# Three rounds of a graph network on one core: teams of unequal size in ascending degree, and the residual input fetched between the rounds

## The chip, the cores and the metric

The kernel runs on one core of a Trainium2 chip. The metric is the device time of one execution in microseconds (us); before the change it is 5835.7 us, the median of three runs (5834.8 to 5836.16). The engines of the core work side by side and wait for each other by semaphores: PE (TensorE, matrix products and transposes), DVE (VectorE), ACT (ScalarE), POOL (GpSimd, here the engine that issues gathers and scatters by index) and SP (SyncE, here the issuer of plain transfers).

## The reference, cut to what matters

There are 6250 nodes with 128 features `x` and, with both directions and self loops, 106250 edges. First three rounds of a mixture-of-experts graph network, added to `x` and normalised; then two graph attention layers, added and normalised again. The edge lists used by the two parts are the same.

```python
h = x @ W_in + b_in
for l in range(3):
    agg = segment_sum(h[src], dst) / deg
    logits = concatenate([h, agg]) @ router_W[l] + router_b[l]
    vals, idx = top_k(logits, 2)
    gate_dense = zeros.at[rows, idx].set(softmax(vals))
    weak = relu(einsum('nh,ehf->nef', agg, weak_W[l]) + weak_b[l])
    sh = relu(einsum('nh,ehf->nef', agg, strong_W1[l]) + strong_b1[l])
    strong = einsum('nef,efh->neh', sh, strong_W2[l]) + strong_b2[l]
    moe = einsum('ne,neh->nh', gate_dense, concatenate([weak, strong]))
    h = h + sigmoid(h @ conf_W[l] + conf_b[l]) * moe
x = layernorm(x + h @ W_out + b_out)
x = layernorm(x + gat2(elu(gat1(x))))      # 4 heads of 32, then 1 head of 128
```

## The kernel before

**Tiling.** Nodes are sorted by degree and cut into 49 groups of 128, one node per partition, so that the nodes of a group have nearly the same number of neighbours. `rank_i` (DVE, in the prelude) sets at which place each group is worked on: place g = 12 (row + 1) mod 49, which mixes large and small groups. A slot is one gather by index on POOL (L591): for every node of a group the hidden row (256 values) of one neighbour. A group takes as many slots as its largest degree needs; the 49 groups have 8 to 34 slots, 798 together, 800 with filling.

**A round.** POOL gathers slot after slot into a ring of 32, in 8 units of four (`SLOTS`), and waits at the third slot of each unit for `ring_free`; SP brings the slot lists, and tells DVE (`arrived`) which units have landed. DVE sums the units of a group (`aggregate`, L865 to L905: L884 the first unit, L890 the middle ones, L894 the last, L901 the sum over slots, L905 the division by the degree into `agg4`). Four groups are a team (`TEAM`); there are twelve teams of four and one of one. The first write of a team into `agg4` waits for `tr_ready`, that is for PE's transposes of the team before. For a team PE transposes (L1655), routes (L1665), and multiplies with four strong experts in two layers (L1681, L1706) and four weak ones (L1693); ACT applies relu and scales with the gates; DVE ranks the logits and makes the gates (L944 to L976), and adds weak (L934, L938) and strong (L925) outputs to `h_res`. ACT stores each finished team into the table of the next round, and POOL waits for all of these stores (`table_done`) before the next round's first gather.

**Order of the work.** It is written out for each engine. In DVE's `step` for team q, four calls of `gather_next` read the groups of team q+1 between the ranking and the additions of team q. At the start of a round PE first takes the own half of the logits for all 49 groups (`own_turn`, `own_logits`), then waits for the weights of the round (`s_wts`), which SP loads after it has told of the first 32 slots. In the third round PE also projects each finished team (`project`) and POOL, after its last neighbour gather, gathers the 49 groups of `x` (L628) into the free ring; `residual` adds them to the projection on DVE.

**Attention.** Two layers gather rows of 136 values in units of 8 slots (`GSLOTS`). DVE finishes seven groups at a time (`finish`, `GBATCH`), PE and ACT make the second layer's table from each such batch, and `table_done` again holds the second layer's first gather.

## Time and profile before

| what | us |
|---|---|
| median of three runs | 5835.7 (5834.8 to 5836.16) |
| the profiled execution | 5835.72 |
| its span | 5834.1 |
| busy in the span: PE | 3208.5 (55%) |
| busy in the span: DVE | 3415.1 (59%) |
| busy in the span: ACT | 1202.4 (21%) |
| busy in the span: POOL | 4160.2 (71%) |
| neighbour gathers of the three rounds (2400) | 305.66 to 3557.53 |
| gathers of `x` (49) | 3566.49 to 3629.54 |
| gathers of the two attention layers (800 each) | 3700.95 to 4712.55, 4742.70 to 5759.21 |
| scatters to `out` (49) | 5760.46 to 5823.63 |

The profile is that of one execution, with times counted from the start of its span. A row of a timeline has the start, the duration, the engine, the line, the operation with its tiles (written <- read), how many alike follow each other, and in brackets how long the engine had been idle and what ended that. "<-issue" is an idle time that the profile has no releaser for. The names of tiles are those of the memory: `x_res` in the rows can stand for `agg4` and for other buffers that share its place. Shares of the whole span mix stages with different limits, so the stages are read apart.

### The profile page before, as it was taken

How to read it: one execution, taken by the hardware profiler on the slowest of the kernel's cores; microseconds unless marked ns; L12 is line 12 of the kernel's file. 1: busy time of each engine (PE TensorE's matmuls, PEld its weight loads, DVE VectorE, ACT ScalarE, POOL GpSimd, SP SyncE). 2: the span in 40 equal slices, each digit the busy share in tenths (PEclk: the TensorE clock that was granted, in tenths of full speed). 3: DMA queues.
4: the chain of work that ended last, by engine and by line, in shares of the span. 5: the costliest groups of instructions: out<-in, count | busy, mean ns of one | idle time of the engine just before them, and what ended most of it. 6: DMA issues, size and time to landing. Idle time of an engine off the chain costs nothing.

```text
span 5834.1 us, 59520 instructions
## 1 busy us (share of the span) xinstructions
PE 3208.5 (55%) x11848; PEld 2036.6 (35%) x11995; DVE 3415.1 (59%) x6741; ACT 1202.4 (21%) x2737; POOL 4160.2 (71%) x4323
## 2 busy tenths in 40 slices
PE   4088889999879899989899999200000000000000
PEld 3065555557545555565565566200000000000000
DVE  3246666773556676546566665555565556566563
ACT  1022323333223233323333333200000000000000
POOL 7777777772777777557777766477777767777777
PEclk8579999998889999979999999655555555555555
DMA  4244444441443333233333332223222222222221
GB/s 106 79 141 107 112 112 110 108 109 49 143 109 111 108 110 110 80 113 105 101 104 99 102 95 66 56 59 59 59 59 59 59 46 55 55 56 55 55 56 50
DMA packets 249575, 500.72 MB, mean 86 GB/s; under 512 B 104203, under 2 KB 133444, under 8 KB 249050
## 3 DMA queue, kind: packets, MB, share of 16 engines
q0 software_dynamic: 176592, 446.04, 29.6%
q1 hardware_dynamic: 56234, 33.56, 2.2%
q10 hardware_dynamic: 16608, 19.67, 1.0%
q14 instruction: 105, 0.86, 0.0%
q8 instruction: 36, 0.59, 0.0%
HBM read 464.21 MB, written 34.76 MB: 86 GB/s over the span
## 4 chain that ended last, share of the span: by engine, by line
POOL 24%; PE 21%; issue 16%; DVE 15%; DVEq 13%; DMA 6%; ACT 2%; SPq 1%; ACTq 0%; POOLq 0%
POOL ring L591 21%; PE ps_w1a L1681 4%; PE ps_w1b L1681 4%; PE ps_gate L1706 3%; DMA ring<-gat_tab,stage 3%; DVE ps_wide L1139 3%; PE ps_wide L1706 3%; PE ps_weak_a L1693 2%; DMA ring<-hidden_tab,stage 2%; PE ps_weak_b L1693 2%; DVE ps_wide L934 2%; DVEq L887 2%; DVEq L1171 2%; DVEq L1181 1%; DVEq L1184 1%
## 5 line engine op out<-in xcount | busy, mean ns | idle before, releaser
L591 POOL DMA_INDIRECT ring<-hidden_tab,stage x2400 | 2307.6, 962 | 955.0 <-issue 888.9
L591 POOL DMA_INDIRECT ring<-gat_tab,stage x1600 | 1539.9, 962 | 589.8 <-issue 545.8
L890 DVE TENSOR_TENSOR ps_wide<-ps_wide,ring 128x1024 f32<-128x1024 f32 x450 | 557.7, 1239 | 208.9 <-SPq L418 125.5
L1681 PE MATMUL ps_w1a<-agg_team_t,wbuf 128*128 128x512 f32 (+1 forms) x1248 | 562.3, 573 | 7.3 <-ACT strong L1347 5.9
L1706 PE MATMUL ps_gate<-wbuf,strong 128*128 128x256 f32 x2400 | 559.9, 379 | 0.0
L1681 PE MATMUL ps_w1b<-agg_team_t,wbuf 128*128 128x512 f32 (+1 forms) x1248 | 556.0, 568 | 0.0
L1810 PE MATMUL ps_w1a<-ident,agg_team_t 128*128 128x128 f32 x28 | 7.8, 434 | 995.7 <-DVE agg_team_t L1217 995.7
L1706 PE MATMUL ps_wide<-wbuf,strong 128*128 128x256 f32 x2304 | 537.2, 379 | 0.0
L1706 PEld LDWEIGHTS ps_gate<-wbuf,strong 128*128 128x128 f32 x2400 | 432.6, 190 | 111.2 <-issue 47.7
L1499 ACT ACTIVATE ps_gate<-shifted 128x36 f32<-128x36 f32 x296 | 60.4, 204 | 1859.9 <-DVEq L1128 1846.7
L1706 PEld LDWEIGHTS ps_wide<-wbuf,strong 128*128 128x128 f32 x2304 | 415.3, 190 | 78.5
L1145 DVE TENSOR_REDUCE h_res<-ps_wide 128x1188 f32 (+1 forms) x296 | 410.9, 1388 | 0.1
L934 DVE TENSOR_REDUCE ps_wide<-weak 128x256 f32<-128x1024 f32 x147 | 285.0, 1939 | 184.6 <-ACT weak L1368 168.1
L1139 DVE TENSOR_TENSOR ps_wide<-ring,ps_gate 128x1056 f32<-128x1056 f32 x296 | 372.9, 1260 | 0.0
L1347 ACT ACTIVATE strong<-ps_w1a,b_t 128x512 f32<-128x512 f32 (+1 forms) x312 | 206.9, 663 | 745.1 <-PE ps_w1a L1681 745.1
L1810 PEld LDWEIGHTS ps_w1a<-ident,agg_team_t 128*128 128x128 f32 x28 | 5.0, 217 | 997.8 <-DVE agg_team_t L1217 997.8
L894 DVE SCALAR_TENSOR_TENSOR ps_wide<-ring,before_cut,ps_wide 128x256 f32<-128x256 f32 x588 | 246.6, 485 | 174.7 <-SPq L418 134.9
L1693 PE MATMUL ps_weak_a<-wbuf,agg_team_t 128*128 128x512 f32 x588 | 288.1, 614 | 105.8 <-ACT weak L1368 94.5
L1681 PEld LDWEIGHTS ps_w1a<-agg_team_t,wbuf 128*128 128x128 f32 x1248 | 229.8, 191 | 306.6 <-issue 296.5
L1681 PEld LDWEIGHTS ps_w1b<-agg_team_t,wbuf 128*128 128x128 f32 x1248 | 231.5, 190 | 275.5 <-issue 275.5
L1111 DVE TENSOR_TENSOR score<-ring,h_res 128x32 f32 (+1 forms) x296 | 57.0, 192 | 436.2 <-SPq L422 380.9
L1693 PE MATMUL ps_weak_b<-wbuf,agg_team_t 128*128 128x512 f32 x588 | 277.5, 594 | 0.0
(352 smaller groups left out, 4467.4 us busy)
## 6 DMA issues: line engine op xcount, KB each, us to landing
ring<-hidden_tab,stage POOLq DMA_INDIRECT x2400, 2.8
ring<-gat_tab,stage POOLq DMA_INDIRECT x1600, 2.5
hidden_tab<-h_res ACTq DMA_DIRECT2D x24, 512.0 KB, 3.0
hidden_tab<-h_res SPq DMA_DIRECT2D x12, 512.0 KB, 8.7
wbuf<-in_L_gnn_strong_W SPq DMA_DIRECT2D x6, 1024.0 KB, 10.0
wbuf<-in_L_gnn_strong_W SPq DMA_DIRECT2D x12, 512.0 KB, 13.8
gat_tab<-h_res ACTq DMA_DIRECT2D x7, 476.0 KB, 3.7
gat_tab<-h_res ACTq DMA_DIRECT2D x12, 272.0 KB, 2.4
```

What stands on the lines that cost most here:

```text
L591: return pool.indirect_dma_start(out=ring[:, b, 0:width], out_offset=None, in_=table, in_offset=bass.IndirectOffsetOnAxis(ap=stage[:, half ...
L887: dve.drain()
L890: nc.vector.tensor_tensor(wide_s, wide_s, rows(u), ALU.add).then_inc(ring_free, 1)
L894: nc.vector.scalar_tensor_tensor(wide_s[:, b, :], slot(last, b), before_cut[:, bass.ds(g + 1, 1), b:b + 1].rearrange("p a s -> p (a s)"), ...
L934: nc.vector.tensor_reduce(wide[:, 0:H], weak[j % 2][:].rearrange("p e n -> p n e"), AX.X, ALU.add)\
L1139: last = nc.vector.tensor_tensor(terms[:, 0:GSLOTS, :, :], rows_of(unit)[:, :, 0:HEADS * HC].rearrange("p s (h c) -> p s h c", c=HC), p[:, ...
L1145: nc.vector.tensor_reduce(sums(g), terms.rearrange("p s h c -> p (h c) s"), AX.X, ALU.add)
L1171: dve.drain()
L1347: nc.scalar.activation(strong[s % 2][:, c, 0:size * P], ps_w1[c % 2][:, 0:size * P], ACT.Relu, bias=b1_t[:, k:k + 1]).then_inc(relu_ready, 1)
L1681: last = mm(ps_w1[c % 2][:, 0:size * P], w1_w[:, k, s, c * P:(c + 1) * P], agg_team_t[:, k, 0:size * P], start=k == 0, stop=k == 1)
L1693: last = mm(ps_weak[x][:], agg_team_t[:, k, j * P:(j + 1) * P], wk_w[:, k, x * 512:(x + 1) * 512], start=False, stop=k == 1)
L1706: last = mm(o, strong[s % 2][:, c, j * P:(j + 1) * P], w2_w[:, c, s, :], start=False, stop=c == 3)
```

## The change

- Groups are worked on in ascending degree: place g = 48 - row instead of the mixed order.
- Teams have the sizes 1, 3, ten times 4, 2, 2, 1 (`SIZES`); the loops of all engines run over team 3 to 10, the others are written out. Slots per team are 8, 29, 46, 51, 55, 58, 62, 65, 68, 72, 76, 82, 44, 48, 34; before they were 44, 62, 79, 69, 62, 75, 60, 61, 75, 56, 59, 74, 22.
- The router multiplies with each group's aggregate as the stationary operand and gives 9 columns per group directly, with the bias by a product with a row of ones; before it gave 9 rows, which ACT copied and PE turned. ACT takes the logits before the first relu.
- In steps 11 to 14 DVE ranks, makes the gates and adds the first weak output before it reads the next team's first group (`rank_first`).
- `x` is gathered after the first round's neighbours (20 groups) and the second's (29), into the ring; SP stores it to `x_tab` at the start of the following round, and POOL waits for that (`x_stored`) at the eighth slot of each pair of ring fills. In the third round ACT loads four groups at a time back into `x_team` at the end of steps 2 to 12, and DVE makes their residual in steps 3 to 13; five groups come late, by SP.
- The normalised rows are written straight into `x_res`, and the copy of all of it is dropped.
- Attention batches are six of 7, then 5 and 2.

```diff
-STRIDE = 12
 BATCH = 4
 GBATCH = 7
-GBATCHES = GROUPS // GBATCH
+GSIZES = (GBATCH,) * 6 + (5, 2)
+GBATCHES = len(GSIZES)
+GFIRST = tuple(sum(GSIZES[:b]) for b in range(GBATCHES + 1))
 CHUNKS = H // (GSLOTS * HEADS)
 PLAIN, LAST, FIRST = 5, 6, 7
 TEAM = 4
-TEAMS = GROUPS // TEAM
-BATCHES = TEAMS + 1
-STORES = 2 * BATCHES + BATCHES
+SIZES = (1, 3) + (TEAM,) * 10 + (2, 2, 1)
+TURNS = len(SIZES)
+FIRST_OF = tuple(sum(SIZES[:t]) for t in range(TURNS + 1))
+LOOP = (3, 11)
+X_FROM = (RING * HP - GROUPS * IN) // HP
+X_PIECES = ((0, 8), (8, 20), (20, 32), (32, 44), (44, 49))
+BATCHES = -(-GROUPS // BATCH)
+STORES = 2 * TURNS + BATCHES
 SROWS = 64
...
+                if r in (1, 2):
+                    for a, b in (X_PIECES[0:2], X_PIECES[2:])[r - 1]:
+                        if a == 0:
+                            sp.wait_ge(ggathered[GUNITS - 1], 16 * GSLOTS)
+                        else:
+                            sp.wait_ge(x_landed[(a - GSLOTS) // (3 * BATCH)], 16 * (b - a))
+                        sp.dma_start(x_tab[:, a:b, :], x_ring[:, a:b, :]).then_inc(x_stored, 16)
+                if r == LAYERS:
+                    sp.wait_ge(ring_free, bodies * (UNITS * LAYERS) + UNITS)
+                    sp.dma_start(x_ring[:, EARLY:GROUPS, :], x_tab[:, EARLY:GROUPS, :]).then_inc(x_late, 16)
...
+                        if r in (1, 2) and half == 0 and b == X_FROM:
+                            pool.wait_ge(x_stored, 16 * (2, len(X_PIECES))[r - 1])
+                            pool.sem_inc(half_begun, 1)
...
-                if r == LAYERS:
-                    pool.wait_ge(x_kept, 1)
...
-                if r == LAYERS - 1:
-                    pool.wait_ge(ring_free, bodies * (UNITS * LAYERS) + UNITS)
+                if r < 2:
+                    pool.wait_ge(ring_free, bodies * (UNITS * (r + 1)) + UNITS)
                     pool.sem_inc(half_begun, 1)
-                    pool.wait_ge(agg_ready, LAYERS * BATCHES)
-                    for g in range(GROUPS):
+                    for g in (range(0, 20), range(20, GROUPS))[r]:
                         pool.indirect_dma_start(out=x_ring[:, g, :], out_offset=None, in_=x,
                                                 in_offset=bass.IndirectOffsetOnAxis(ap=perm[:, g, 0:1], axis=0))\
-                            .then_inc(ggathered[GUNITS - 1] if g < GSLOTS else x_landed[(g - GSLOTS) // (3 * TEAM)], 16)
+                            .then_inc(ggathered[GUNITS - 1] if g < GSLOTS else x_landed[(g - GSLOTS) // (3 * BATCH)], 16)
                 if r < LAYERS - 1:
-                    pool.wait_ge(table_done, 16 * BATCHES * (r + 1))
...
-            nc.vector.tensor_scalar(rank_i[:, 0, :], rank_i[:, 0, :], 1.0, float(STRIDE), ALU.add, ALU.mult)
+            nc.vector.tensor_scalar(rank_i[:, 0, :], rank_i[:, 0, :], -1.0, float(GROUPS - 1), ALU.mult, ALU.add)
...
+                def step(q, t, rank_first=False):
+
+                    size, before, after = SIZES[t], SIZES[t - 1] if t else 0, SIZES[t + 1] if t + 1 < TURNS else 0
+                    g = q * TEAM + (FIRST_OF[t] - t * TEAM)
...
-                    def between():
-                        if r == LAYERS - 1 and spare:
-                            residual(spare.pop(0))
-
-                    spare = list(meanwhile)
-                    gather_next(0)
-                    if after == 1:
-                        fill_up(r)
-                    if tail:
-                        add_strong(r, q - 1, NS - 1, TEAM)
-                    rank_experts(r, q, size)
+                    def tile(j):
+                        return (FIRST_OF[t] + j + r * GROUPS) % 2
+
+                    if not rank_first:
+                        gather_next(0)
+                    if t:
+                        add_strong(r, q - 1, NS - 1, before, q * TEAM + (FIRST_OF[t - 1] - t * TEAM))
+                    rank_experts(r, q, size, g)
                     weigh_experts(r, q, size)
-                    add_weak(r, q, 0, size)
+                    add_weak(r, g, 0, tile(0))
+                    if rank_first:
+                        gather_next(0)
+                        if t == TURNS - 2:
+                            fill_up(r)
                     for s in range(1, NS):
+                        if s == 2 and r == LAYERS - 1 and LOOP[0] <= t < TURNS - 1:
+                            residual(q - LOOP[0], (q - LOOP[0]) * BATCH, x_team, BATCH)
                         gather_next(s)
-                        between()
-                        add_strong(r, q, s - 1, size)
-                        between()
+                        add_strong(r, q, s - 1, size, g)
                         if s < size:
                             dve.drain()
-                            add_weak(r, q, s, size)
-
-                for j in range(TEAM):
-                    done = aggregate(r, 0, j)
+                            add_weak(r, g, s, tile(s))
+
+                for j in range(SIZES[0]):
+                    done = aggregate(r, 0, j, j)
                 done.then_inc(agg_ready, 1)
-                step(0, TEAM, TEAM, False)
-                with dve.Fori(1, TEAMS - 1) as q:
-                    step(q, TEAM, TEAM)
-                step(TEAMS - 1, TEAM, 1, meanwhile=range(0, 6))
-                step(TEAMS, 1, 0, meanwhile=range(6, TEAMS))
+                for t in range(LOOP[0]):
+                    step(t, t)
+                with dve.Fori(LOOP[0], LOOP[1]) as q:
+                    step(q, LOOP[0])
+                for t in range(LOOP[1], TURNS):
+                    step(t, t, True)
                 if r == LAYERS - 1:
                     variances(0, EARLY)
-                add_strong(r, TEAMS, NS - 1, 1)
+                add_strong(r, TURNS - 1, NS - 1, 1, GROUPS - 1)
 
 
...
-            def router(r, q, size):
-
-                n = q + r * BATCHES
-                lg = ps_weak[0][0:NE + 1, 0:size * P]
-                w(pe, weak_copied, n * 8)
+            def router(r, q, size, g):
+
+                n = q + r * TURNS
+                w(pe, weak_copied, (g + r * GROUPS) * 2)
                 for k in range(2):
                     pe.wait_ge(tr_copied, n * 2 + (k + 1))
-                    last = mm(lg, rt_w[:, r, 2 + k, :], agg_team_t[:, k, 0:size * P], start=k == 0, stop=k == 1)
-                last.then_inc(lgT_ready, 1)
-
-            def turn_logits(r, q, size):
-
-                pe.wait_ge(lgT_copied, q + (r * BATCHES + 1))
+                mm(ps_weak[1][:, 0:size * 16], ones_row[:], rt_bias[0:1, r, 0:size, :].rearrange("a j e -> a (j e)"), start=True, stop=False)
                 for j in range(size):
-                    last = mm(ps_weak[1][:, j * 16:j * 16 + NE + 1], logit_t[:, j * P:(j + 1) * P], ident[0:NE + 1, 0:NE + 1], start=True, stop=True)
+                    for k in range(2):
+                        last = mm(ps_weak[1][:, j * 16:j * 16 + NE + 1], agg_team_t[:, k, j * P:(j + 1) * P], rt_w[:, r, 2 + k, :],
+                                  start=False, stop=j == size - 1 and k == 1)
                 last.then_inc(logits_ready, 1)
 
...
-                    logits_t(r, q, size)
+                    logits(r, q, size)
                     relu(r, q, size, 0)
-                    logits(r, q, size)
...
+                    if r == LAYERS - 1 and 2 <= t < TURNS - 2:
+                        w(act, x_used, q - 2)
+                        act.dma_start(x_team, x_tab[:, bass.ds((q - 2) * BATCH, BATCH), :]).then_inc(x_back, 16)
 
                 if r == 0:
                     act.wait_ge(s_long, 1)
                     act.wait_ge(s_dummy, 16 * (LAYERS + 5))
+                if r == LAYERS - 1:
+                    act.wait_ge(x_stored, 16 * len(X_PIECES))
```

POOL between the first and the second round, before. `ring<-hidden_tab0` is a neighbour gather of the first round, `hidden_tab1` one of the second.

```order
L591 DMA ring<-hidden_tab0,stage 128x257 [waits ring_free]
L591 DMA ring<-hidden_tab0,stage 128x257
L620 ISA
L620 COMPARE_AND_BRANCH
L617 UNCONDITIONAL_BRANCH [waits table_done]
L617 ISA
L591 DMA ring<-hidden_tab1,stage 128x256 [waits staged0]
L591 DMA ring<-hidden_tab1,stage 128x256
L600 ISA
```

The same place after:

```order
L650 DMA ring<-in_x,perm 128x128 [waits ring_free]
L650 DMA ring<-in_x,perm 128x128 x19
L640 UNCONDITIONAL_BRANCH [waits table_done]
L640 ISA
L613 DMA ring<-hidden_tab1,stage 128x256 [waits staged0]
L613 DMA ring<-hidden_tab1,stage 128x256
L625 ISA
L613 DMA ring<-hidden_tab1,stage 128x256 [waits ring_free]
L613 DMA ring<-hidden_tab1,stage 128x256 x3
L625 REGISTER_ALU
L613 DMA ring<-hidden_tab1,stage 128x256 [waits ring_free]
L613 DMA ring<-hidden_tab1,stage 128x256 [waits x_stored]
```

Twenty gathers of `x` now stand between the last neighbour gather and the wait for the table, and the eighth gather of the next round waits for `x_stored`.

DVE in the step of the last team of four, before: the end of the reading of the following group (L898 to L905), the filling units (L909), then the last strong addition and the ranking (L944).

```order
L898 SCALAR_TENSOR_TENSOR ps_wide<-h_res,self_on,ps_wide 128x256
L901 TENSOR_REDUCE part<-ps_wide 128x256
L905 TENSOR_SCALAR x_res<-part,rdeg 128x256 [waits tr_ready]
L909 UNCONDITIONAL_BRANCH
L909 ISA
L862 ISA [waits arrived]
L862 ISA
L862 COPY spots<-ring 128x4
L909 ISA
L909 COMPARE_AND_BRANCH
L925 TENSOR_TENSOR h_res<-h_res,scaled_d 128x1024 [waits mo_copied]
L944 TENSOR_TENSOR logit<-logit,x_res 128x36 [waits logits_copied]
```

The step of the last team of four after: the gates end (L987), the weak output is added (L946, L949), and then the reading of the next team begins (L895, L878).

```order
L987 TENSOR_TENSOR gates<-gate_ab 128x32
L946 TENSOR_REDUCE ps_wide<-weak0 128x256 [waits weak_copied]
L949 TENSOR_TENSOR h_res<-h_res,ps_wide 128x256
L329 TENSOR_LOAD unit_at
L329 ISA x2
L330 TENSOR_LOAD unit_at
L330 ISA x2
L895 TENSOR_SCALAR from_cur<-before_cut 128x4
L897 REGISTER_ALU
L878 ISA [waits arrived]
L878 ISA
L878 COPY spots<-ring 128x4
```

The reading of the next group has moved behind the ranking, the wait for the gates and the wait for `weak_copied`.

## Rows read from the trace of the kernel before

**Rows 1.** the page: groups (busy, mean ns of one), DMA issues (us to landing).

```profile
L591 POOL DMA_INDIRECT ring<-hidden_tab,stage x2400 | 2307.6, 962 | 955.0 <-issue 888.9
...
wbuf<-in_L_gnn_strong_W SPq DMA_DIRECT2D x12, 512.0 KB, 13.8
gat_tab<-h_res ACTq DMA_DIRECT2D x7, 476.0 KB, 3.7
```

**Rows 2.** line L591 by itself, second round: first to last start, waits (us, times).

```profile
L591 POOL DMA_INDIRECT ring<-hidden_tab,stage x800: 942/946/1958, 1418.8 to 2433.2; - x160
...
  DVE ps_wide L884: 8.0, 14
  DVE ps_wide L890: 6.4, 21
```

**Rows 3.** timeline of POOL (start, length, [idle before]): first gather of each round.

```profile
305.66 0.94 POOL L591 DMA_INDIRECT ring<-hidden_tab,stage  x1 [9.78 <-issue]
...
1418.78 0.95 POOL L591 DMA_INDIRECT ring<-hidden_tab,stage  x1 [90.94 <-issue]
...
2523.91 0.94 POOL L591 DMA_INDIRECT ring<-hidden_tab,stage  x1 [89.73 <-issue]
```

**Rows 4.** timelines of PE and DVE, last team of the second round.

```profile
2495.24 0.27 PE L1655 MATMUL ps_w1a<-ident,x_res 128*128 128x128 f32 x1
...
2511.76 0.42 DVE L938 TENSOR_TENSOR h_res<-h_res,ps_wide 128x256 f32<-128x256 f32 x1
...
2520.62 0.43 DVE L925 TENSOR_TENSOR h_res<-h_res,scaled_d 128x256 f32<-128x256 f32 x1 [2.31 <-ACT scaled_d L1356]
```

**Rows 5.** timeline of PE, starts of neighbouring teams, second and third round.

```profile
2012.43 0.60 PE L1655 MATMUL ps_w1a<-ident,x_res 128*128 128x128 f32 x4
...
2089.36 0.60 PE L1655 MATMUL ps_w1a<-ident,x_res 128*128 128x128 f32 x4
...
3124.61 0.60 PE L1655 MATMUL ps_w1a<-ident,x_res 128*128 128x128 f32 x4
...
3206.63 0.60 PE L1655 MATMUL ps_w1a<-ident,x_res 128*128 128x128 f32 x4
```

**Rows 6.** timelines of DVE and PE, one team of the third round.

```profile
2851.85 0.17 DVE L879 TENSOR_SCALAR from_cur<-before_cut 128x4 f32 x1 [0.99 <-issue]
...
2861.42 0.35 DVE L905 TENSOR_SCALAR x_res<-part,rdeg 128x256 f32<-128x256 f32 x1 [0.16 <-issue]
...
2868.71 0.60 PE L1655 MATMUL ps_w1a<-ident,x_res 128*128 128x128 f32 x4
...
2891.91 0.23 DVE L961 TENSOR_SCALAR gate_n<-ex 128x8 f32<-128x8 f32 x1 [9.02 <-ACT ex L1338]
...
2897.72 0.42 DVE L938 TENSOR_TENSOR h_res<-h_res,ps_wide 128x256 f32 x1 [0.19 <-issue]
```

**Rows 7.** timeline of POOL in the third round.

```profile
3095.96 0.95 POOL L591 DMA_INDIRECT ring<-hidden_tab,stage  x1 [0.30 <-issue]
...
3157.97 0.94 POOL L591 DMA_INDIRECT ring<-hidden_tab,stage  x1 [6.73 <-DVE ps_wide L884]
```

**Rows 8.** timeline of SP, second round: issue of the last weights.

```profile
1462.94 9.69 SPq L448 DMA_DIRECT2D wbuf<-in_L_gnn_strong_W  x4
```

**Rows 9.** timeline of PE, first team of the second round.

```profile
1487.55 1.09 PE L1655 MATMUL ps_w1a<-ident,x_res 128*128 128x128 f32 x4 [15.40 <-DVE x_res L905]
```

**Rows 10.** timelines of POOL and DVE, end of the third round.

```profile
3566.49 1.55 POOL L628 DMA_INDIRECT ring<-in_x,perm  x1 [8.02 <-DVE x_res L905]
...
3629.54 0.94 POOL L628 DMA_INDIRECT ring<-in_x,perm  x1 [0.30 <-issue]
...
3658.51 0.43 DVE L925 TENSOR_TENSOR h_res<-h_res,scaled_d 128x256 f32<-128x256 f32 x1 [0.20 <-ACT scaled_d L1356]
```

**Rows 11.** timelines of DVE and POOL between the attention layers.

```profile
4724.62 0.20 DVE L1199 TENSOR_SCALAR strong<-h_res 128x28 f32<-128x28 f32 x1
...
4742.70 1.26 POOL L591 DMA_INDIRECT ring<-gat_tab,stage  x1 [29.21 <-issue]
```

More of the change, by code:

```diff
@@ L71 @@
 EARLY_X = 6
-EARLY = (TEAMS - 1) * TEAM
+EARLY = FIRST_OF[TURNS - 3]
+LATE = GROUPS - EARLY
 LOWEST = -1.5e38
@@ L1627, in own_turn @@
                 else:
-                    pe.wait_ge(h_done, (r - 1) * BATCHES + q + 1)
+                    pe.wait_ge(h_done, (r - 1) * TURNS + sum(first < q * BATCH + size for first in FIRST_OF[:TURNS]))
                 for k in range(2):
@@ L1730, in _, with step @@
             for r in range(LAYERS):
-                def step(q, size, after, tail=True):
-                    projects = tail and r == LAYERS - 1
-                    if tail:
-                        second(r, q - 1, TEAM, NS - 1)
+                def step(q, t):
+                    size, before = SIZES[t], SIZES[t - 1] if t else 0
+                    g = q * TEAM + (FIRST_OF[t] - t * TEAM)
+                    projects = t and r == LAYERS - 1
+                    if t:
+                        second(r, q - 1, before, NS - 1)
                     turn_agg(r, q, size)
-                    router(r, q, size)
+                    router(r, q, size, g)
                     strong_first(r, q, size, 0)
-                    turn_logits(r, q, size)
-                    weak_experts(r, q, size, 0)
+                    weak_experts(r, q, g, 0)
                     for s in range(1, NS):
```

372 lines of the change are left out of this document (189 added, 183 removed).

## The prediction

> **What bounds the kernel now.** The profiled execution took 5835.72 us, 5834.1 of them span; the median of the three runs is 5835.7, so the sum is made against that and nothing is scaled. I read the page's table of groups first: the neighbour gathers (L591 on POOL) lead it [rows 1]. Then I took line L591 of the second round by itself: 800 gathers, 1014.4 us from first to last, hence 1014.4 / 799 = 1.27 us per slot, and only 8.0 + 6.4 = 14.4 us of waiting for DVE to free the ring [rows 2]. So inside a round the gathers hardly ever stop; what remains is the time between rounds. They begin at 305.66, 1418.78 and 2523.91 [rows 3], so the first two cost 1113.1 and 1105.1 us, of which the last 90.94 and 89.73 are POOL standing still. The timeline of PE and DVE says why: the last neighbour gather goes out at 2433.2, but PE begins the last team (one group) only at 2495.24, having a whole team of four ahead of it, and 25.8 us later DVE adds its last expert (2521.05) [rows 4]. Only then is the table complete; the next gather comes 2.9 us later. This tail is what smaller last teams can shorten.
>
> **What PE and DVE need.** A team of four whose data is there takes 2089.36 - 2012.43 = 76.9 us of PE, and 3206.63 - 3124.61 = 82.0 in the third round, where projection is added [rows 5]. A team of one takes 25.8 [rows 4]; two and three lie between, about 43 and 60. DVE reads a group of two middle units in 2861.77 - 2851.85 = 9.9 us; of a team that PE starts at 2868.71 the gates can be made at 2891.91, and the first weak output is added at 2898.1, 29.4 us after the start [rows 6].
>
> **How far POOL may run ahead.** The ring has 32 slots in units of four, and at the third slot of a unit POOL waits until the place of the unit after it is free: it gets 26 to 30 slots ahead of DVE, 28 on average. The trace shows what that is in practice: the first seven teams have 451 slots (from the degrees of the inputs; slot counts below are from there too), the last of these went out at 3095.96, and PE started the seventh team at 3124.61 [rows 5, 7]. So POOL was 28.6 / 1.25 = 23 slots past it, and 33 us later it stood for 6.73 us until DVE freed a unit [rows 7]. I use: when PE starts a team, POOL is at most 23 slots past that team. DVE's reading for the following team is tied to PE (one aggregate buffer, freed by PE's transposes), so PE's rate is then POOL's limit.
>
> **Ascending order: the start.** Slots per team now are 8, 29, 46, 51, 55, 58, 62, 65, 68, 72, 76, 82, 44, 48, 34; before they were a mixed 44 to 79 and a last 22. 76 us hold 60 slots, so the early teams bring POOL less than it could fetch. Zero is the round's first gather. Team 0 has its 8 slots early, but the weights are issued behind the first arrivals: the last four between 1462.94 and 1472.63 [rows 8], the last of them some 51 us in, landing 13.8 us later [rows 1]: t0 = 64. Before, PE waited for the first aggregate till 1487.55, 68.8 us in [rows 9]. With 8 + 9 slots read and 28 ahead, POOL stops near slot 46, at 58 us, until DVE frees the next group. Team 0 needs 26 us of PE, but DVE must rank, add a weak output (2512.18 - 2495.24 = 17 [rows 4]) and read two more groups with an addition between (2 x 9.9 + 3): t1 = 104. For team 1, DVE has the weak output at about 25 and then three groups with their additions (3 x 10 + 11): 66, against 60 of PE: t2 = 170. From there PE is the slow one: 76 each (76.9 less 0.9 for the shorter router), plus 6 for two restarts at a lower clock (3 us each, an estimate from transposes of 1.09 instead of 0.60 us [rows 9, 5]). t5 = 170 + 3 x 76 + 6 = 404, with 247 + 23 = 270 slots out; unheld, POOL would have had 318. Later teams have more than 60 slots and POOL runs free: 404 + 530 x 1.27 = 1077 instead of 1014. In the third round (81 per team) it is held until t6 = 500, 332 slots out: 500 + 468 x 1.27 = 1094.
>
> **Ranking first, the last four teams.** Before, DVE read the next group and then ranked; in the last four steps it now ranks, waits for the gates and the weak output, and only then reads. By [rows 6] this is 29 us, 23 slots, without freeing a unit. At the first such step the ring just bears it; at the next, POOL is already ahead, because a team of 44 slots (56 us) is fetched within 76 us of PE. I take 7 + 12 = 19 us per round; the bounds are 0 and 35.
>
> **The tail.** After the last gather: 8 us of DVE (POOL waited 8.02 us for it in the third round [rows 10]), 26 of PE, 2.9 of store. Round one: 1077 + 19 + 8 + 26 + 3 = 1133, **+20**; its 20 x gathers fit under that (1096 + 9 + 25 = 1130). Round two: 29 x gathers, which lay unseen beside PE's last teams in the third round, now stand on POOL between two rounds. All 49 took 63.05 us from first to last [rows 10], 1.31 each: 1096 + 1 + 8 + 28 x 1.31 + 1.3 = 1143, later than PE's 1133: **+38**. Round three: a team of one takes 25.8 + 82.0 - 76.9 = 31; 1094 + 19 + 8 + 30 = 1151 against 3658.94 - 2523.91 = 1135.0 until now [rows 10, 3]: **+16**. From there to attention 13 small batches on ACT set the pace in both kernels; I take 0 (-6 to +6, since the residual of five late groups replaces that of one, and the dropped copy of x lay beside ACT: uncovered it would give 3 back).
>
> **The rest.** Batches of 2 instead of 7 at the end of the first attention layer: 18.1 us lie between DVE's last sum (4724.62) and the next gather (4742.70) [rows 11], among them a 476 KB store of 3.7 us [rows 1]. If all of it shrank to two sevenths it would give 12.9, if half of it is fixed 6.5: **-10**, bounds -5 and -13. At the very end the scatters to `out` follow POOL's last gather without a pause, so the small last batch gains nothing there. The stores of x: the second and third rounds' eighth gather waits for SP to have written x away; **+3** (0 to 10, SP's larger transfers taking up to 13.8 us [rows 1]). ACT waits for them too before it copies the third round's own logits; that phase ended at 1487.55 - 15.40 = 1472.15 [rows 9], 53 us into the round, and may slip by 11 us before it passes t0: 0, at most +6. ACT's loads of x and DVE's earlier residual (about 3 us a step, estimated from three passes as in [rows 6]) lie beside PE. Four fewer rank operations in the prelude: **-1**.
>
> Sum: -1 + 20 + 38 + 16 + 3 - 10 = +66; 5835.7 + 66 = 5901.7, **5902 us**.
>
> **Rivals.** *The start doesn't hold POOL so long* (faster). If teams 1 and 2 start when PE is ready (64 + 26 = 90, 90 + 60 = 150 instead of 170) and ranking first costs nothing, each round is 20 + 19 = 39 us shorter: 5902 - 117 = 5785. For it: DVE is idle for a good part of a team, 9.02 us in one wait [rows 6], and small groups may take it less than the one measured. Against: the waits for the gates are PE's and ACT's, and remain. The sign turns where a round is 22 us better than I work out. *Only ranking first is free*: 5902 - 57 = 5845. For it: 23 slots are less than 28. Against: POOL stops there now [rows 7]. *The clock* (slower still). After 15.40 us of idling, four transposes took 1.09 us [rows 9] instead of 0.60 [rows 5]: the lower of the two levels, 1.2 instead of 2.4 GHz. The new start has two or three more such idle times, and late teams of 72 to 82 slots (91 to 104 us of gathering) idle before each start too; five per round at 3 us on the path are 45 us: 5947. Against: PE idled before gather-bound teams until now as well, and POOL didn't slow down.
> The Trainium skill, "TensorE: Matmul & The Clock Gate", section "Why this matters for your kernels", says to leave no idle gaps between bursts of matmuls, since TensorE then falls back to half its clock; it speaks against first teams so small that PE waits for the next. The trace agrees (1.09 against 0.60 us), and by that rule alone the sum would be the last rival's.
>
> **Chances.** Forecast 0.53, start not held 0.17, ranking free 0.14, clock 0.16. "Same" is within 0.2%, about what a measurement of this kernel can tell: 5824 to 5847. The second rival lies at that edge, half within and half above, and takes part of its spread from the first: faster 0.18, same 0.11, slower 0.71. The range reaches from 5790 (most of the way to the first rival) to 5955 (the clock, with the x stores' 7 us more), which leaves out about 2 in 10.
>
> **What will show it.** Gathers from first to last: 1096 us in the first two rounds and 1113 in the third, where the second had 1014. POOL waiting for the ring near the start of each round, some 60 us by team 5, and again before the last three teams. PE starting teams 1 and 2 at 104 and 170 us, then every 76. The last x gather of round two coming after the table is stored, that of round one before. 8 us instead of 18 between the attention layers. I am wrong if POOL's waits stay below 30 us per round, or if PE begins teams 1 and 2 without a wait.

## The result and the profile after

The changed kernel takes 5977.63 us (median of 8 runs, 5972.93 to 5984.09) against 5834.79 us before (8 runs): a ratio of 1.0245 with a 95% interval of 1.0234 to 1.0256, so it is some 143 us slower. The forecast was 5902 us, with a range to 5955. The direction was right; the forecast loss of 66 us was less than half of what came.

The profiled execution has a span of 5975.2 us against 5834.1. By the first gather of each stage the 141.1 us lie here:

| stretch, first gather to first gather | before | after | difference | forecast |
|---|---|---|---|---|
| up to the first round | 305.7 | 303.9 | -1.8 | -1 |
| first round | 1113.1 | 1154.0 | +40.9 | +20 |
| second round | 1105.1 | 1155.7 | +50.6 | +38 |
| third round and projection | 1177.0 | 1227.5 | +50.5 | +19 |
| first attention layer | 1041.8 | 1038.2 | -3.6 | -10 |
| second layer to the end | 1091.4 | 1095.9 | +4.5 | 0 |

The line of the gathers (L613 after, L591 before) by itself, one block for each round: count, first and last start, and what ended POOL's waits (us, times). It answers [rows 2].

```profile
L613 POOL DMA_INDIRECT ring<-hidden_tab,stage x800: 940/946/1946, 303.9 to 1416.9; - x160
...
  DVE ps_wide L900: 104.9, 13
  DVE ps_wide L906: 4.9, 16
...
L613 POOL DMA_INDIRECT ring<-hidden_tab,stage x800: 940/946/1956, 1457.9 to 2565.7; - x160
...
  DVE ps_wide L900: 103.5, 17
  DVE ps_wide L906: 5.2, 17
...
L613 POOL DMA_INDIRECT ring<-hidden_tab,stage x800: 940/946/1905, 2613.6 to 3754.4; - x160
...
  DVE ps_wide L900: 138.2, 20
  DVE ps_wide L906: 7.6, 25
```

POOL now waits 109.8, 108.7 and 145.8 us per round for DVE to free the ring (the sums of the two waits of each block), where it waited 16.1, 14.4 and 35.6 us before. The gathers take 1113.0, 1107.8 and 1140.8 us from first to last. The loss is where the forecast looked for it. Its beginning, in the second round, on the timelines of PE and POOL (start, length, [idle before <- what ended it]):

```profile
1521.55 0.44 PE L1688 MATMUL ps_w1a<-ident,x_res 128*128 128x128 f32 x1 [12.43 <-issue]
...
1543.69 0.94 POOL L613 DMA_INDIRECT ring<-hidden_tab,stage  x1 [28.62 <-DVE ps_wide L900]
...
1560.51 0.88 PE L1688 MATMUL ps_w1a<-ident,x_res 128*128 128x128 f32 x3 [12.77 <-DVE x_res L921]
...
1627.62 1.09 PE L1688 MATMUL ps_w1a<-ident,x_res 128*128 128x128 f32 x4 [4.32 <-DVE x_res L921]
...
1709.57 0.60 PE L1688 MATMUL ps_w1a<-ident,x_res 128*128 128x128 f32 x4
```

Measured from the round's first gather (1457.9) PE begins its first four teams at 63.7, 102.6, 169.7 and 251.7 us; the forecast had 64, 104, 170. POOL stops once 46 slots are out, for 28.62 us. What was not foreseen is the pace after that. In the third round the six teams of four that don't wait for their data follow each other in 82.6 to 85.1 us (85.1 in three of them) instead of the expected 81. The start of such a team on PE's timeline, and the same stretch in windows of 2 us, then a whole team, the second next and the one after it (the stretch and its length; busy us and instructions of PE, PEld, which loads PE's stationary operands, DVE, ACT and POOL; then the granted clock, where 1.00 is 2.4 GHz and 0.50 is 1.2 GHz; the share of time in which the DMA engines were busy, and GB/s):

```profile
3035.98 0.60 PE L1688 MATMUL ps_w1a<-ident,x_res 128*128 128x128 f32 x4
3036.42 0.60 PE L1688 MATMUL ps_w1b<-ident,x_res 128*128 128x128 f32 x4
3038.05 0.43 PE L1697 MATMUL ps_weak_b<-rt_bias,ones_row 1*128 1x64 f32 x2 [1.03 <-ACT agg_team_t L1342]
3038.41 2.66 PE L1700 MATMUL ps_weak_b<-rt_w,agg_team_t 128*128 128x9 f32 x16
3040.92 3.76 PE L1710 MATMUL ps_w1a<-agg_team_t,wbuf 128*128 128x512 f32 x4
3044.47 2.78 PE L1710 MATMUL ps_w1b<-agg_team_t,wbuf 128*128 128x512 f32 x4
3047.09 1.88 PE L1710 MATMUL ps_w1a<-agg_team_t,wbuf 128*128 128x512 f32 x4
```

```profile
3038.00:3040.00 2.00, 1.95 (x14) 1.89 (x14) 1.62 (x3) 0.00 (x0) 1.69 (x2) 0.86 0.37 113
3040.00:3042.00 2.00, 2.00 (x8) 1.48 (x8) 1.36 (x2) 0.20 (x1) 1.39 (x3) 0.50 0.27 84
3042.00:3044.00 2.00, 2.00 (x4) 0.93 (x3) 1.55 (x3) 0.00 (x0) 1.58 (x2) 0.50 0.44 131
3044.00:3046.00 2.00, 2.00 (x3) 0.67 (x2) 1.74 (x6) 0.69 (x1) 1.50 (x2) 0.50 0.31 86
3046.00:3048.00 2.00, 2.00 (x6) 0.86 (x5) 1.55 (x2) 0.69 (x1) 1.39 (x3) 0.93 0.37 111
...
3036.00:3121.10 85.10, 83.86 (x304) 52.36 (x307) 56.32 (x107) 27.57 (x56) 57.37 (x61) 0.96 0.33 95
...
3206.20:3289.66 83.46, 82.22 (x304) 51.53 (x307) 56.49 (x108) 27.57 (x56) 61.59 (x64) 0.98 0.36 104
3289.66:3372.22 82.56, 80.67 (x304) 50.53 (x306) 57.27 (x108) 28.19 (x58) 62.63 (x66) 1.00 0.37 108
```

PE is hardly idle here, and yet the clock falls to half while it works on the 16 products of the new router (8 in the code, each of them two on the engine), which have only 9 columns. Four wide products that take 1.88 us at full clock then take 3.76 and 2.78. The fall isn't the same in every team: three of the six have a mean clock of 0.96 and take 85.1 us, two have 0.98, one has 1.00 and takes 82.6. The kernel before held 1.00 through a whole team of this round:

```profile
3124.60:3206.60 82.00, 81.14 (x297) 49.75 (x300) 53.73 (x95) 28.25 (x57) 57.30 (x61) 1.00 0.33 96
```

The end of the second round, by ACT's and POOL's timelines: the last store of the table, the last gather of `x`, the first of the next round.

```profile
2603.35 0.35 ACTq L1395 DMA_DIRECT2D hidden_tab<-h_res  x1
...
2612.33 0.95 POOL L650 DMA_INDIRECT ring<-in_x,perm  x1 [0.30 <-issue]
2613.58 0.94 POOL L613 DMA_INDIRECT ring<-hidden_tab,stage  x1 [0.30 <-issue]
```

As forecast, the second round ends with `x` and not with the table: before, the next gather came 2.8 us after that store ([rows 3] against a store at 2521.13), now 10.2 us.

### The profile page after: what moved, and what is told of

Same layout as the page of the kernel before. It is cut to its first block, busy times and chain, and to the rows that moved or that the text cites. A ratio compares the mean times of both kernels' runs of the same rounds, so it can differ in the third digit from the quotient of the medians.

```text
span 5975.2 us, 60643 instructions
## 1 busy us (share of the span) xinstructions
PE 3290.2 (55%) x12466; PEld 2198.0 (37%) x12607; DVE 3429.8 (57%) x6866; ACT 1208.9 (20%) x2832; POOL 4155.4 (70%) x4324
## 4 chain that ended last, share of the span: by engine, by line
PE 29%; POOL 26%; issue 15%; DVE 10%; DVEq 9%; DMA 5%; ACT 2%; POOLq 0%; ACTq 0%; SPq 0%
POOL ring L613 23%; PE ps_w1a L1710 6%; PE ps_w1b L1710 5%; PE ps_gate L1734 4%; PE ps_wide L1734 4%; DMA ring<-gat_tab,stage 3%; DVE ps_wide L1158 3%; PE ps_weak_a L1721 3%; PE ps_weak_b L1721 2%; DMA ring<-hidden_tab,stage 1%; PE ps_weak_b L1700 1%; DVEq L1190 1%; DVE ps_wide L946 1%; DVEq L903 1%; DVEq L1203 1%
## 5 line engine op out<-in xcount | busy, mean ns | idle before, releaser
L613 POOL DMA_INDIRECT ring<-hidden_tab,stage x2400 | 2302.5, 959 | 1076.0 <-issue 711.7
L613 POOL DMA_INDIRECT ring<-gat_tab,stage x1600 | 1545.2, 966 | 602.4 <-issue 559.8
L1710 PE MATMUL ps_w1a<-agg_team_t,wbuf 128*128 128x512 f32 (+3 forms) x1440 | 629.2, 563 | 14.7 <-ACT strong L1363 10.8
L1734 PE MATMUL ps_gate<-wbuf,strong 128*128 128x256 f32 x2688 | 628.4, 380 | 0.0
L1710 PE MATMUL ps_w1b<-agg_team_t,wbuf 128*128 128x512 f32 (+3 forms) x1440 | 588.6, 533 | 0.0
L1734 PEld LDWEIGHTS ps_gate<-wbuf,strong 128*128 128x128 f32 x2688 | 485.4, 191 | 115.1 <-issue 41.8
L1734 PE MATMUL ps_wide<-wbuf,strong 128*128 128x256 f32 x2016 | 470.4, 379 | 0.0
L1734 PEld LDWEIGHTS ps_wide<-wbuf,strong 128*128 128x128 f32 x2016 | 363.4, 190 | 68.7
L1710 PEld LDWEIGHTS ps_w1a<-agg_team_t,wbuf 128*128 128x128 f32 x1440 | 280.4, 206 | 281.6 <-issue 246.0
L1363 ACT ACTIVATE strong<-ps_w1a,b_t 128x512 f32<-128x512 f32 (+3 forms) x360 | 219.5, 610 | 807.0 <-PE ps_w1a L1710 806.9
L1710 PEld LDWEIGHTS ps_w1b<-agg_team_t,wbuf 128*128 128x128 f32 x1440 | 279.6, 203 | 271.7 <-issue 253.7
L946 DVE TENSOR_REDUCE ps_wide<-weak 128x256 f32<-128x1024 f32 x147 | 284.7, 1937 | 115.3 <-ACT weak L1383 96.4
L1363 ACT ACTIVATE strong<-ps_w1b,b_t 128x512 f32<-128x512 f32 (+3 forms) x360 | 219.5, 610 | 303.7 <-PE ps_w1b L1710 301.9
```

What stands on the lines that cost most here:

```text
L613: return pool.indirect_dma_start(out=ring[:, b, 0:width], out_offset=None, in_=table, in_offset=bass.IndirectOffsetOnAxis(ap=stage[:, half ...
L946: nc.vector.tensor_reduce(wide[:, 0:H], weak[tile][:].rearrange("p e n -> p n e"), AX.X, ALU.add).then_inc(weak_added, 1)
L1363: nc.scalar.activation(strong[s % 2][:, c, 0:size * P], ps_w1[c % 2][:, 0:size * P], ACT.Relu, bias=b1_t[:, k:k + 1]).then_inc(relu_ready, 1)
L1710: last = mm(ps_w1[c % 2][:, 0:size * P], w1_w[:, k, s, c * P:(c + 1) * P], agg_team_t[:, k, 0:size * P], start=k == 0, stop=k == 1)
L1734: last = mm(o, strong[s % 2][:, c, j * P:(j + 1) * P], w2_w[:, c, s, :], start=False, stop=c == 3)
```

## The experiments

Every kernel was timed beside the kernel before on the same chip, and that one's median differed from batch to batch (5828 to 5835), so the ratios are compared. 0.001 of ratio is 5.8 us. The changed kernel stands at 1.0245. Names that begin with `a` are the changed kernel with one part undone or altered, with `b` the kernel before with one part added, with `c` attempts at a faster one.

**First batch: one part undone at a time.** DVE reads first in the last four steps again:

```diff
                     if not rank_first:
                         gather_next(0)
+                        if t == TURNS - 2:
+                            fill_up(r)
...
-                    step(t, t, True)
+                    step(t, t)
```

> The changed kernel, but in all steps DVE reads the next team's first group before it ranks, as the kernel before did. Theory A (the last four steps stop POOL at slots 702 and 746, 10.7 + 12.3 us in the first round): these two waits go, each round is some 20 us shorter, 5977 - 60 = about 5917. Theory B (the tail hangs on PE and the gates, which now come later): part of it is lost again, 5977 - 40 = about 5937 or more. If ranking first costs nothing, 5977.

5983.28 us, ratio 1.0265 (1.0248 to 1.0283): not faster, if anything 12 us slower. The two waits of POOL are indeed gone (the gathers of the first round take 1090.7 us, 22 less), but the time comes back behind them: from the last gather to the next round's first it is 72.8 us instead of 41.0. On PE's timeline in the last team of two:

```profile
1409.88 0.61 PE L1721 MATMUL ps_weak_a<-wk_parts,even_rows 128*128 128x512 bf16 x1 [26.86 <-ACT weak L1385]
```

While DVE reads the 34 slots of the last group as they arrive, the gates of the team wait, ACT can't weigh its first weak output, and PE stands for 26.86 us. The wait moved from POOL to PE. Both theories were wrong in size: in this kernel ranking first costs about what it gives.

The two small first teams made one of four:

```diff
-SIZES = (1, 3) + (TEAM,) * 10 + (2, 2, 1)
+SIZES = (TEAM,) * 11 + (2, 2, 1)
...
-LOOP = (3, 11)
+LOOP = (2, 10)
```

> The changed kernel in ascending order with teams of 11 x 4, 2, 2, 1: only the first teams of 1 and 3 are one team of 4. Theory A (the ascending order itself holds POOL, since early teams have few slots): the waits of POOL up to slot 290 stay near 78 us, the time within 15 us of 5977. Theory B (the two small first teams cost PE time: at 170 us only four groups are done, where a team of four would be done by about 140): some 25 us per round are given back, about 5900.

5887.2 us, 1.0098 (1.0081 to 1.0114): 86 us back, though the order is still ascending. On PE's timeline in the second round (first gather 1426.7):

```profile
1490.77 1.08 PE L1688 MATMUL ps_w1a<-ident,x_res 128*128 128x128 f32 x4 [11.08 <-issue]
...
1571.96 0.60 PE L1688 MATMUL ps_w1a<-ident,x_res 128*128 128x128 f32 x4
```

PE gets to the fifth group of the round at 1571.96 - 1426.7 = 145.3 us, where the teams of 1 and 3 got there at 169.7. That is 24 us per round, and the three rounds became 27.8, 25.4 and 27.5 us shorter. POOL's waits up to slot 290 of the first round fell from 78.9 to 48.2 us.

The mixed order with everything else as changed (the formula of `rank_i` from before):

> The changed kernel with the mixed order of before (place 12 (row + 1) mod 49), all team sizes and everything else as changed. Theory A (the order): POOL's waits at the start of a round nearly vanish, the last gather comes 60 to 80 us earlier, 5977 - 100 = about 5880 or less. Theory B (team sizes and ranking first): the waits only move to other slots, 5967 (5950 to 5985).

5968.18 us, 1.0241 (1.0224 to 1.0259): no gain that can be told. POOL in the first round, which begins at 302.78, at slots 46, 730 and 766:

```profile
388.76 0.95 POOL L613 DMA_INDIRECT ring<-hidden_tab,stage  x1 [28.77 <-DVE ps_wide L906]
...
1286.80 0.95 POOL L613 DMA_INDIRECT ring<-hidden_tab,stage  x1 [20.91 <-DVE ps_wide L906]
...
1355.43 0.94 POOL L613 DMA_INDIRECT ring<-hidden_tab,stage  x1 [23.00 <-DVE ps_wide L906]
```

The stop at slot 46 stays, but half of the waits up to slot 290 are gone (36.7 us left of 78.9 in this round): that half belongs to the ascending order. The gain is lost again at the end of the round. The two waits near the end are 20.91 and 23.00 us, where the changed kernel has 11.06 and 12.61, and from the last gather to the next round's first it is 58.7 us instead of 41.0. Theory A falls; the waits move, as theory B said.

The router of before in the changed kernel:

```diff
-                mm(ps_weak[1][:, 0:size * 16], ones_row[:], rt_bias[0:1, r, 0:size, :].rearrange("a j e -> a (j e)"), start=True, stop=False)
+                    last = mm(lg, rt_w[:, r, 2 + k, :], agg_team_t[:, k, 0:size * P], start=k == 0, stop=k == 1)
+                last.then_inc(lgT_ready, 1)
...
-                    for k in range(2):
-                        last = mm(ps_weak[1][:, j * 16:j * 16 + NE + 1], agg_team_t[:, k, j * P:(j + 1) * P], rt_w[:, r, 2 + k, :],
-                                  start=False, stop=j == size - 1 and k == 1)
+                    last = mm(ps_weak[1][:, j * 16:j * 16 + NE + 1], logit_t[:, j * P:(j + 1) * P], ident[0:NE + 1, 0:NE + 1], start=True, stop=True)
```

> The changed kernel with the router of before (9 rows of 512 columns, copied by ACT and turned). Theory A (16 narrow products of 9 columns per team let the granted clock fall to 0.50 for 2 to 6 us, as the third round shows at 3040 to 3046): the team period of the third round falls from 85 to about 82 us and that round by 10 to 20 us; in all 5950 to 5970. Theory B (the clock falls for another reason there): the period stays or grows by the 0.9 us that the longer router needs, 5977 to 5990.

5926.26 us, 1.0165 (1.0148 to 1.0182): 47 us back, more than either theory said. A middle team of its third round:

```profile
2920.60:3002.60 82.00, 81.46 (x301) 49.74 (x300) 54.16 (x105) 28.21 (x57) 54.17 (x57) 1.00 0.32 92
```

82.0 us at a clock of 1.00, as in the kernel before; a middle team of the second round takes 76.9 us, also at 1.00, where the changed kernel's take 76.7 to 79.1. The three rounds take 1143.5, 1142.9 and 1205.3 us.

**Second batch: parts added to the kernel before, and combinations.**

> The kernel before with only the changed router (a bias product and 9 columns per group). Theory A (narrow products lower the clock): the teams of the third round that PE paces take 84 to 86 us instead of 82, the third round ends 10 to 25 us later, the first two change by less than 8; 5835 + 20 = about 5855. Theory B (the router is only shorter, 0.9 us per team): 5835 or up to 10 less.

5856.1 us, 1.0042 (1.0026 to 1.0059): the router alone costs 25 us, 13 of them in the third round of the profile (1190.1 for 1177.0), where teams that PE paces take 82 to 85 us. One of them:

```profile
3307.40:3392.70 85.30, 84.27 (x307) 52.05 (x306) 53.16 (x100) 27.57 (x56) 64.66 (x68) 0.96 0.37 104
```

Theory A holds.

> The kernel before with only the attention batches of six times 7, then 5 and 2. The forecast's term was -10 (bounds -5 and -13). The trace of the changed kernel shows 6.9 us less between the layers, and 6 us more inside the second layer's gathers (1022.7 for 1016.5). If that increase belongs to the batches, the time is 5835 within 3 us; if it has another cause, 5828.

5826.38 us, 0.9991 (0.9981 to 1.0): about 5 us less, 0 to 11 by the interval. The gap between the layers shrank as forecast, from 30.2 to 20.5 us; the second layer's gathers took 1020.1 us instead of 1016.5 and the first layer's 1.2 more. POOL's first gather of the second layer:

```profile
4731.23 2.51 POOL L593 DMA_INDIRECT ring<-gat_tab,stage  x1 [19.54 <-issue]
```

POOL doesn't wait more there: its idle time between the second layer's gathers fell by 2.4 us. The gathers themselves took 6.0 us longer, nearly all of it in those of more than 1.2 us, 22 instead of 16, of which the first (2.51 us, 1.26 before) is one. What lengthens these is open.

Teams of 11 x 4, 2, 2, 1 and reading first together:

> The changed kernel in ascending order with teams of 11 x 4, 2, 2, 1, and reading first in all steps: two edits together. If the small first teams and ranking first are what costs (some 77 and 41 us), 5977 - 118 = about 5860; if the order holds POOL whatever the teams are, 5920 or more.

5902.79 us, 1.0123 (1.0106 to 1.0140), against 1.0098 with ranking first: reading first gains nothing here either. That expectation was wrong, for the reason the first run shows.

A first try at a faster version:

> A version meant to be faster than both: mixed order, teams of 11 x 4, 3, 2, the router of before, reading first; x between the rounds, residuals in the third round and attention batches as changed. The last teams of 3 and 2 shorten the tail by some 8 to 10 us per round; x gathers between the rounds cost 5 to 10 in the second; the batches give 0 to 7. Expected 5815 (5800 to 5835).

5798.03 us, 0.9943 (0.9926 to 0.9959): 33 us faster than before.

**Third batch.** The changed router in four pieces between the wide products, so that no run of narrow ones arises:

```diff
+                    if s == 0:
+                        router_piece(r, size, c)
...
-                    logits(r, q, size)
                     relu(r, q, size, 0)
+                    logits(r, q, size)
```

> The changed kernel with the changed router, but its 8 narrow products of the four groups stand in four pieces between the wide products of the first strong expert, and ACT takes the logits after the first relu. Theory A (it is the unbroken run of narrow products behind the pause for the transposes that lets the granted clock fall): the clock stays at 1.00 in the middle teams, their periods are 75 to 77 us and 80 to 82 in the third round, the time falls as with the old router or by up to 10 us more, 5977 - 55 = about 5920. Theory B (each narrow product costs, wherever it stands): periods near those of the changed kernel, 5965 to 5980.

5943.03 us, 1.0188 (1.0171 to 1.0205): 33 us back. On PE's timeline a team of the third round, and its window:

```profile
3012.62 1.98 PE L1714 MATMUL ps_w1a<-agg_team_t,wbuf 128*128 128x512 f32 x4
3014.44 0.51 PE L1703 MATMUL ps_weak_b<-rt_w,agg_team_t 128*128 128x9 f32 x4
3014.80 1.96 PE L1714 MATMUL ps_w1b<-agg_team_t,wbuf 128*128 128x512 f32 x4
```

```profile
3010.20:3091.90 81.70, 80.45 (x304) 50.81 (x307) 56.36 (x107) 27.43 (x56) 57.45 (x61) 1.00 0.34 100
```

The same products at the same number, and the clock stays at 1.00; the team takes 81.7 us. The pause of 1.03 us before the router is there too. So it is the unbroken run behind that pause, not the products as such; whether the run would do it at another place no run tells. The last 13 us to the old router are not explained by these middle teams; 9 of them lie in the third round, where PE is 3 us later by team 3 and 2 us more are lost between the last two teams (52.6 us for 50.3), in teams that begin after a wait.

> The changed kernel, ascending, with teams of 11 x 4, 2, 2, 1 and the router of before: two edits that gave 90 and 51 us each alone. If they act on different stretches they add up: 5977 - 141 = about 5836, and what is left of the change (ascending order, ranking first, x, batches) is worth nothing in sum. If both only shorten the same hold of POOL, about 5870.

5847.08 us, 1.0025 (1.0016 to 1.0035): 128 us back by both, 86 and 47 alone. They add up. All that is left of the change, the order among it, is worth 15 us in sum.

> The kernel before with ascending order alone, its twelve teams of four and one of one. Theory A (forecast: early teams with less than 60 slots hold POOL, what it lost is missing at the end): the last gather comes 30 to 50 us later per round, and the tail after it grows no shorter, 5831 + 60 = about 5890. Theory B (order is nearly free, as in the changed kernel, where mixing gave back 9 us): 5831 to 5845.

5948.63 us, 1.0200 (1.0183 to 1.0217): 117 us slower, twice what theory A said. In the kernel before the order alone costs nearly as much as the whole change did. The gathers of the second round, and the end of that round on DVE and PE:

```profile
L591 POOL DMA_INDIRECT ring<-hidden_tab,stage x800: 940/946/1999, 1455.7 to 2503.2; - x160
...
  DVE ps_wide L884: 45.5, 16
  DVE ps_wide L890: 7.0, 23
```

```profile
2513.09 0.35 DVE L905 TENSOR_SCALAR x_res<-part,rdeg 128x256 f32<-128x256 f32 x1
...
2570.24 0.27 PE L1655 MATMUL ps_w1a<-ident,x_res 128*128 128x128 f32 x1
```

POOL loses 33 us (1047.5 for 1014.5), and the last group is summed at 2513.4 but waits 57 us for PE, which has the team of the four next largest groups (92 slots) ahead of it. But the hold at the end is old: before, the last group of this round waited 54 us in the same way, and from the last gather to the next round's first it is 95.7 us here and 90.7 before. Of the 38 us that the round loses, 33 are those of POOL, which waits 46.2 us up to slot 290 (2.4 before).

A version by what was found so far (the two main edits of it):

```diff
-            nc.vector.tensor_scalar(rank_i[:, 0, :], rank_i[:, 0, :], -1.0, float(GROUPS - 1), ALU.mult, ALU.add)
+            nc.vector.tensor_scalar(rank_i[:, 0, :], rank_i[:, 0, :], 1.0, 46.0, ALU.add, ALU.mult)
...
-SIZES = (1, 3) + (TEAM,) * 10 + (2, 2, 1)
+SIZES = (TEAM,) * 10 + (3, 2, 2, 2)
```

> A version meant to beat the others: place 46 (row + 1) mod 49, which gives the teams slots near the number that PE's time for a team holds, teams of 10 x 4, 3, 2, 2, 2, the router of before, reading first, x and batches as changed. If the end of a round hangs on PE's backlog, the smaller last teams bring 15 to 20 us per round against the version with 12 and 3, 2 (5798): about 5750. If it hangs on the gathers and x, no more than 10: 5788 or above.

5753.12 us, 0.9864 (0.9847 to 0.9880): 79 us faster than the kernel before, as expected. Against the version of 5798 us both the order and the last teams differ, so what each of them gives isn't shown. Its gathers in the second round run without a stop of note, and the round takes 1081.9 us instead of 1105.1:

```profile
L613 POOL DMA_INDIRECT ring<-hidden_tab,stage x800: 942/946/1892, 1386.4 to 2400.0; - x160
...
  DVE ps_wide L912: 6.1, 20
  DVE ps_wide L906: 2.7, 9
```

**Fourth batch: what was still open.**

> The changed kernel with teams of 11 x 4, 2, 2, 1, the router of before and the mixed order; against the same in ascending order (5847) only the order differs. Theory A (with twelve teams of four and a last one the ascending order cost 115 us, but small last teams take that away, since the largest groups are then in teams that PE finishes fast): 5835 to 5850. Theory B (the order costs by itself, about a third of the 115 us or more): 5810 or less.

5850.75 us, 1.0035 (1.0021 to 1.0049), against 1.0025 in ascending order: the time is what theory A said, but its reason is not shown. In the first round POOL waits only 2.1 us up to slot 290 here, where it waits 41.3 in ascending order; but 19.6 and 22.7 us at slots 730 and 766 (8.2 and 12.8 at 702 and 746 there), and from the last gather on 55.2 us instead of 40.3. Two costs cancel. The late waits seem to come with ranking first: the version of 5798 us, which has the mixed order too, but reads first and has last teams of 3 and 2, stops for no more than 2 us at any slot of that round and is 53 us faster than this one. So the order may well cost something with small last teams; no two runs that read first differ in it alone.

> The fastest version so far (place 46 (row + 1) mod 49; 5753), with teams of 1, 3, 9 x 4, 3, 2, 2, 2 instead of 10 x 4, 3, 2, 2, 2: small first teams alone. Theory A (PE and DVE need 25 us more per round for the first four groups, whatever the order): 5753 + 75 = about 5830. Theory B (it costs only where early teams are small in slots too): 5753 to 5775.

5814.78 us, 0.9973 (0.9963 to 0.9982), against 0.9864: 64 us slower by the two small first teams alone, in an order that mixes small and large groups. Its rounds are 25.9, 19.3 and 20.5 us longer. Theory A holds.

> The fastest version so far (5753) with the changed router in four pieces between the wide products instead of the router of before. By the shorter router 0.3 us per team of four, 10 teams in each round: 5745 to 5753. If the pieces still lower the clock in teams that wait for gathers, 5755 to 5775.

5754.34 us, 0.9871 (0.9855 to 0.9888): the same as with the old router. The new one can be had for nothing if it is spread, but gains nothing.

## Why the forecast went wrong

**The start of a round: right numbers, one owner of two.** In the second round t0, t1, t2 and the beginning of the stop at slot 46 (57.2 us in, forecast 58) came within 3 us, and so did t5 (406.7 us with 265 slots out, forecast 404 with 270). But the forecast set all of this under the ascending order. Of the 78.9 us that POOL waits up to slot 290 in the first round, 36.7 stay with the mixed order and 48.2 with a first team of four; with both, and the router of before, 2.1 are left. So the order does hold POOL, as the forecast said, but undoing it gains nothing in this kernel (1.0241), since the mixed order waits at the end instead, while the two small teams cost 86 us in ascending order and 64 in another. The reason stands in the forecast's own working: with 1 and 3 groups DVE's ranking, gates and weak output come twice before five groups are read, so PE starts the fifth at 170 us; a team of four has it at 145. The forecast never made that comparison. Of the two signs by which it would have called itself wrong, both about the start, neither appeared.

**The pace after it: the term that failed.** "From there PE is the slow one: 76 each (76.9 less 0.9 for the shorter router)" counts an economy of 0.9 us per team, for which the forecast names no row. It became a loss: mostly 78.4 us in the second round and 85.1 in the third (81 forecast), against 76.9 and 82.0 with the old router, because the clock is at half for a part of each such team. With the old router the three rounds measure 1143.5, 1142.9 and 1205.3 against 1154.0, 1155.7 and 1227.5, which is 45.5 us of the 75 that the sum lacks in the profiled execution (77 by the medians). The forecast had the clock among its rivals (5947, the nearest of its numbers), but with another mechanism, PE idling before teams. The Trainium skill, "TensorE: Matmul & The Clock Gate", section "Why this matters for your kernels", ties the fall to idle gaps between bursts of matmuls. This trace shows another case: the clock fell while PE was busy, after a pause of 1.03 us that left the clock at 1.00 where the same products stood apart.

**The first round was paced by DVE.** There PE began the fifth to eighth of its middle teams 0.06 us after DVE's last sum, having waited 1.7 to 3.5 us for it, at intervals of 80.4 to 83.3 us; DVE has an extra copy per unit in that round. The forecast let PE pace all rounds alike. With the old router the first round still ends 10 us later than forecast, 5 of them in the gathers and 6 behind the last one (42.8 us, forecast 8 + 26 + 3); the second ends where it was forecast (1143). That the 5 are DVE's is likely, but no run takes the copy away.

**Ranking first: right wait, wrong price.** 7 + 12 us were forecast at the second and third of these steps. 10.7 and 12.3 were measured in the first round, but 10.6, 17.8 and 5.6 in the third, 34 instead of 19. And taking them away brought nothing, because the reading that is put ahead holds the gates and PE. A wait was counted as a cost without asking what stands in its place.

**The tail and `x`: right; the rest: partly.** From the last gather to the next round's first the second round takes 47.9 us, forecast 47, with `x` last. The stores of `x`, put at +3, cost nothing that the trace shows: POOL idles 0.30 us before its eighth gather, as before those around it. The sum takes 30 us for the third round's last team, where its own line gives 31. Attention to attention the gap fell, but 3.6 of the 9.7 us came back in the next layer's gathers when the batches were changed alone; in the changed kernel the gap itself kept 2.8 us more, and the gathers of both layers took 9.5 us longer than before, so the term of -10 came to +1. From the last gather to the end nothing was gained: 73.2 us for 74.9, as said.

**What remains.** Of the 75 us, about 46 are the router, about 10 the first round, about 11 the attention layers. The rest, 9, is the third round (1205.3 with the old router against 1177 + 19), where POOL's waits in the last three steps, 8.8, 17.9 and 4.4 us, are 31 us instead of 19. Why the gathers of the attention layers grew is open.

## What to carry to other kernels

A small first piece doesn't start a pipeline early if its fixed chain (rank, gate, first output) is nearly as long as that of a full one: count when the same amount of work is done, not when the first piece is. Small last pieces do shorten the tail: reading first, it is 92 us with last teams of 4 and 1, 80 with 3 and 2, 68 with 3, 2, 2 and 2 (the last in another order). A hold that goes at one end of a round can come back at the other, so look at both before calling a part free. Undo parts of a change one by one, and together, before believing which of them costs: here the order looked guilty, and cost 117 us in the kernel before, but two parts that looked like gains made up 128 of the 143 us.

## What the runs showed of the hardware

TensorE's granted clock fell from 1.00 to 0.50 in five of the six teams of the third round that PE paced, in a stretch in which it was busy 1.95 of 2 us and more: after a pause of 1.03 us behind the transposes it had 16 products of 9 columns to do, 2.66 us long. In the team shown it was low for some 7 us, and the team took 85.1 us; in the two teams of 83.4 us it was low for half as long, and in one of 82.6 us it didn't fall, so the same work doesn't always bring the fall. Put in fours between wide products, behind the same pause, the same products left the clock at 1.00. With the old router (4 products of 512 columns at that place, behind a pause of 0.54 us) it stayed at 1.00 as well. In the second round the fall was shorter (0.98 over a team, 1.00 in one).
